# Node statistics of a graph network: centred rows and rows plus bias accumulated by TensorE in PSUM, and target counting by 250 lines of 400 nodes

### What is the reference?

```python
x = _layernorm(x + _L0_gnn_ref(x, edge_attr_48, src, dst, L0_gnn_eps), axis=-1)
x = _layernorm(x + _L1_gnn_ref(x, edge_weight, src, dst), axis=-1)
x = _layernorm(x + _L2_gnn_ref(x, edge_weight1, L2_gnn_weight1, L2_gnn_weight2, L2_gnn_bias1, L2_gnn_bias2, src, dst, edge_type_8), axis=-1)
x = _layernorm(x + _L3_gnn_ref(x, L3_gnn_theta_w, L3_gnn_theta_b, L3_gnn_phi_w, L3_gnn_phi_b, src, dst), axis=-1)
```

### Which lines change?

Counting: the same 100,000 cells are laid out as 250 lines of 400 nodes. The one-hot of the line has 250 columns instead of 128 and is written by four instructions with a per-partition scalar instead of one with two broadcast operands; the one-hot of the place has 400 columns instead of 800. The eight matmuls of a group keep their shape.

Node stage: TensorE, idle there before, forms x minus its mean as two accumulating products (identity times x, and -1/48 times identity times the broadcast row sum), and the rows plus bias likewise, in PSUM; ScalarE squares from PSUM, VectorE scales from PSUM. VectorE's two instructions for the same are gone. The order in VectorE's and ScalarE's bodies is moved by one more chunk, and the squares have buffers of their own.

```diff
-                        nc.vector.tensor_tensor(hot_no[b][:, :, :], steps_h[:, 0:P].unsqueeze(1).to_broadcast([P, T, P]), col(line_no, g).unsqueeze(2).to_broadcast([P, T, P]), ALU.is_equal)
                         dve.wait_ge(s_mark, g + 1)
                         for t in range(T):
-                            last = nc.vector.tensor_scalar(hot_at[b][:, t, :], steps_h[:, :], marks[b][:, t:t + 1], None, ALU.is_equal)
+                            nc.vector.tensor_scalar(hot_no[b][:, t, :], lines_h[:, :], marks[b][:, 0, t:t + 1], None, ALU.is_equal)
+                            last = nc.vector.tensor_scalar(hot_at[b][:, t, :], steps_h[:, :], marks[b][:, 1, t:t + 1], None, ALU.is_equal)
...
-                                last = nc.tensor.matmul(psC[h], hot_no[b][:, t, 0:HP], hot_at[b][:, t, h * HALF:(h + 1) * HALF],
+                                last = nc.tensor.matmul(psC[h], hot_no[b][:, t, h * HP:(h + 1) * HP], hot_at[b][:, t, :],
...
-                        nc.scalar.activation(nq[b][:, :, :], nd[b][:, :, :], ACT.Square).then_inc(s_done, 1)
+                        nc.scalar.activation(split(nq[b]), in_rows(ps[b]), ACT.Square).then_inc(s_done, 1)
...
+                    def center(i, s):
+                        n, b = i * U + s, s % 2
+                        pe.wait_ge(s_nx[s], 32 * i + 32)
+                        wait(pe, s_x2, n - 1)
+                        pe.sem_inc(pe_turn, 1)
+                        for h in range(2):
+                            nc.tensor.matmul(in_rows(ps1[b])[:, h, :, :], ident[0:HP, 0:HP], nx[s][:, h * HR:(h + 1) * HR, :], start=True, stop=False)
+                        pe.wait_ge(s_nm, n + 1)
+                        pe.sem_inc(pe_turn, 1)
+                        for h in range(2):
+                            last = nc.tensor.matmul(in_rows(ps1[b])[:, h, :, :], minus_mean[0:HP, 0:HP], mid(nm[b][:, h * HR:(h + 1) * HR], HR), start=False, stop=True)
+                        last.then_inc(s_c1, 1)
+
+                    def add_bias(i, s):
+                        n, b = i * U + s, s % 2
+                        wait(pe, s_o, n - 1)
+                        pe.sem_inc(pe_turn, 1)
+                        for h in range(2):
+                            nc.tensor.matmul(in_rows(ps2[b])[:, h, :, :], ident[0:HP, 0:HP], bias2c[0:HP, :].unsqueeze(1).to_broadcast([HP, HR, F]), start=True, stop=False)
+                        pe.wait_ge(s_x2, n + 1)
+                        pe.sem_inc(pe_turn, 1)
+                        for h in range(2):
+                            last = nc.tensor.matmul(in_rows(ps2[b])[:, h, :, :], ident[0:HP, 0:HP], wt[s][:, h * HR:(h + 1) * HR, F:2 * F], start=False, stop=True)
+                        last.then_inc(s_c2, 1)
...
-                        nc.vector.scalar_tensor_tensor(out=nd[b][:, :, :], in0=mid(nm[:, :], ROWS), scalar=-1.0 / F, in1=nx[s][:, :, :], op0=ALU.mult, op1=ALU.add).then_inc(s_c1, 1)
...
-                        nc.vector.tensor_tensor(wt[s][:, :, 2 * F:3 * F], nd[b][:, :, :], mid(nr3[:, :], ROWS), ALU.mult).then_inc(s_x3, 1)
+                        nc.vector.tensor_tensor(split(wt[s][:, :, 2 * F:3 * F]), in_rows(ps2[b]), spread(nr3[:, :]), ALU.mult).then_inc(s_x3, 1)
...
-                        ch[4].then(nc.vector.tensor_tensor(wt[s][:, :, F:2 * F], nd[b][:, :, :], mid(nr2[:, :], ROWS), ALU.mult))
-                        nc.vector.tensor_tensor(nd[b][:, :, :], wt[s][:, :, F:2 * F], bias2c[0:HP, :].unsqueeze(1).to_broadcast([HP, ROWS, F]), ALU.add).then_inc(s_c2, 1)
+                        nc.vector.tensor_tensor(split(wt[s][:, :, F:2 * F]), in_rows(ps1[b]), spread(nr2[:, :]), ALU.mult).then_inc(s_x2, 1)
...
-                        part(center, i, s, 0, end)
-                        part(sum3, i, s, 1, end)
-                        part(sum1, i, s, 0, end)
-                        part(third, i, s, 1, end)
-                        part(second, i, s, 0, end)
-                        part(fourth_of, i, s, 1, end)
-                        part(second_rows, i, s, 0, end)
...
+                        part(total, i, s, 0, end)
+                        part(sum1, i, s, 1, end)
+                        part(sum3, i, s, 2, end)
+                        part(second, i, s, 1, end)
+                        part(third, i, s, 2, end)
+                        part(second_rows, i, s, 1, end)
+                        part(fourth_of, i, s, 2, end)
```

More of the change, by code:

```diff
@@ L35 @@
 ROWS = 20
+ROW_LINE, LINES = LINE // 2, 2 * HP
 CHUNKS = LINE // ROWS
@@ L176, in gnn @@
         lneps = sb("lneps", [P, 1])
+        minus_mean = sb("minus_mean", [P, P])
         eps100 = sb("eps100", [P, 1])
@@ L212, in gnn @@
         cr = slots("cr", [P, T, 3], n=2)
-        bank = [ctx.enter_context(nc.psum_tensor(f"bank{b}", [P, GE], F32)) for b in range(8)]
+        banks = ctx.enter_context(nc.psum_tensor("bank", [P, 8, GE], F32))
+        bank = [banks[:, b, :] for b in range(8)]
         def wide(ps, w, n=T):
@@ L333, in gnn @@
         line_no, line_at = fr("line_no", [P, NC]), fr("line_at", [P, NC])
-        steps_h = fr("steps_h", [P, LINE], F16)
+        steps_h, lines_h = fr("steps_h", [P, ROW_LINE], F16), fr("lines_h", [P, LINES], F16)
         fixed = fr("fixed", [P, NC * 5])
@@ L342, in gnn @@
             dr, dp, dn, kind = (sc(n, [NG, GE], I32) for n in ("dr", "dp", "dn", "kind"))
-            at_i, one_i, steps_i = sc("at_i", [NG, GE], I32), sc("one_i", [P, GE], I32), sc("steps_i", [P, LINE], I32)
+            at_i, one_i, steps_i, lines_i = sc("at_i", [NG, GE], I32), sc("one_i", [P, GE], I32), sc("steps_i", [P, ROW_LINE], I32), sc("lines_i", [P, LINES], I32)
             dst, nxt, kind_c, ei, whole_i = (sc(n, [P, NC], I32) for n in ("dst", "nxt", "kind_c", "ei", "whole_i"))
@@ L410, in _ @@
                     nc.gpsimd.iota(at_i[:, :], pattern=[[1, GE]], base=1, channel_multiplier=GE).then_inc(s_ei, 1)
-                    nc.gpsimd.iota(steps_i[:, :], pattern=[[1, LINE]], base=0, channel_multiplier=0).then_inc(s_ei, 1)
+                    nc.gpsimd.iota(steps_i[:, :], pattern=[[1, ROW_LINE]], base=0, channel_multiplier=0).then_inc(s_ei, 1)
+                    nc.gpsimd.iota(lines_i[:, :], pattern=[[1, 2], [2, HP]], base=0, channel_multiplier=0).then_inc(s_ei, 1)
                     nc.gpsimd.iota(ei[:, :], pattern=[[GE, NG + 2], [1, T]], base=1, channel_multiplier=T).then_inc(s_ei, 1)
@@ L443, in _ @@
                             dc.then(ins)
-                    dve.wait_ge(s_ei, 4)
+                    dve.wait_ge(s_ei, 5)
                     nc.vector.tensor_copy(steps_h[:, :], steps_i[:, :])
+                    nc.vector.tensor_copy(lines_h[:, :], lines_i[:, :])
                     nc.vector.tensor_copy(iota1[:, :], one_i[:, :])
@@ L450, in _ @@
                     nc.vector.tensor_scalar(dstc[:, :], dst[:, :], N - 1, None, ALU.min)
-                    dc.then(nc.vector.tensor_scalar(whole_i[:, :], dst[:, :], 1.0 / LINE, None, ALU.mult))
+                    dc.then(nc.vector.tensor_scalar(whole_i[:, :], dst[:, :], 1.0 / ROW_LINE, None, ALU.mult))
                     dc.then(nc.vector.tensor_copy(line_no[:, :], whole_i[:, :]))
-                    dc.then(nc.vector.scalar_tensor_tensor(out=line_at[:, :], in0=line_no[:, :], scalar=-float(LINE), in1=dst[:, :], op0=ALU.mult, op1=ALU.add))
+                    dc.then(nc.vector.scalar_tensor_tensor(out=line_at[:, :], in0=line_no[:, :], scalar=-float(ROW_LINE), in1=dst[:, :], op0=ALU.mult, op1=ALU.add))
                     dc.then(nc.vector.tensor_scalar(over[:, :], line_at[:, :], 0.0, None, ALU.is_lt))
                     dc.then(nc.vector.tensor_tensor(line_no[:, :], line_no[:, :], over[:, :], ALU.subtract))
-                    dc.then(nc.vector.scalar_tensor_tensor(out=line_at[:, :], in0=over[:, :], scalar=float(LINE), in1=line_at[:, :], op0=ALU.mult, op1=ALU.add))
-                    dc.then(nc.vector.tensor_scalar(over[:, :], line_at[:, :], float(LINE), None, ALU.is_ge))
+                    dc.then(nc.vector.scalar_tensor_tensor(out=line_at[:, :], in0=over[:, :], scalar=float(ROW_LINE), in1=line_at[:, :], op0=ALU.mult, op1=ALU.add))
+                    dc.then(nc.vector.tensor_scalar(over[:, :], line_at[:, :], float(ROW_LINE), None, ALU.is_ge))
                     dc.then(nc.vector.tensor_tensor(line_no[:, :], line_no[:, :], over[:, :], ALU.add))
-                    dc.then(nc.vector.scalar_tensor_tensor(out=line_at[:, :], in0=over[:, :], scalar=-float(LINE), in1=line_at[:, :], op0=ALU.mult, op1=ALU.add))
+                    dc.then(nc.vector.scalar_tensor_tensor(out=line_at[:, :], in0=over[:, :], scalar=-float(ROW_LINE), in1=line_at[:, :], op0=ALU.mult, op1=ALU.add))
                     dve.wait_ge(s_first, 32)
@@ L487, in _ @@
                     dve.wait_ge(s_const, 16 * (len(consts) + len(wide_consts) + 13))
+                    nc.vector.tensor_scalar(minus_mean[:, :], ident[:, :], -1.0 / F, None, ALU.mult)
```

(82 more changed lines are left out.)

### Where does the old version spend its time?

The page is one execution under the profiler, slowest core; times in us unless marked ns, Lnnn a source line. Parts: engine busy times, 40 slices in busy tenths (PEclk is TensorE's granted clock), DMA queues, the critical chain, the costliest instruction groups (busy, mean ns, idle before and its releaser), DMA issues. The chain is left out here.

```text
span 4192.2 us, 58139 instructions
## 1 busy us (share of the span) xinstructions
PE 2458.9 (59%) x9282; PEld 1231.0 (29%) x9282; DVE 2826.8 (67%) x7308; ACT 1332.1 (32%) x4703; POOL 2752.0 (66%) x2688
## 2 busy tenths in 40 slices
PE   3730000477775998478564588888873008976554
PEld 2520000233332454222111344444441003333332
DVE  7989999799996787479432477778863225653333
ACT  0023333355553454222110243444431113431111
POOL 4747774577773777677475466667766766647776
PEclk9975555799998998689786698988985559995555
DMA  6947777788886654356322655556642552321111
GB/s 214 405 149 214 220 217 201 189 204 204 208 204 154 182 157 135 90 150 163 85 67 50 141 139 131 138 136 142 144 104 44 155 131 70 73 61 38 37 37 25
DMA packets 513323, 587.90 MB, mean 140 GB/s; under 512 B 222598, under 2 KB 402382, under 8 KB 508182
## 3 DMA queue, kind: packets, MB, share of 16 engines
q1 hardware_dynamic: 365050, 417.75, 32.6%
q0 software_dynamic: 92160, 94.65, 15.3%
q10 hardware_dynamic: 55972, 74.03, 5.5%
HBM read 289.08 MB, written 303.60 MB: 141 GB/s over the span
## 5 line engine op out<-in xcount | busy, mean ns | idle before, releaser
L508 POOL DMA_INDIRECT xdst<-in_x,dstc x400 | 454.9, 1137 | 230.2 <-issue 188.8
L284 POOL DMA_INDIRECT gb<-nodes,ib x400 | 387.4, 968 | 226.6 <-issue 119.8
L268 PE MATMUL bank<-ident,act 128*99 128x128 f32 x400 | 67.6, 294 | 640.1 <-ACT act L910 629.7
L1265 POOL DMA_INDIRECT out<-e_xob,e_ob x256 | 266.2, 1040 | 77.9 <-issue 77.0
L304 PE MATMUL bank<-chosen,rec 128*6 128x512 bf16 x1200 | 298.4, 402 | 0.6 <-ACT packed L901 0.6
L284 POOL DMA_INDIRECT cgb<-layer,ib x160 | 175.5, 1097 | 116.0 <-ACT ib L2397 69.5
L284 POOL DMA_INDIRECT ugb<-nodes,ib x160 | 160.5, 1003 | 132.4 <-issue 78.6
L297 PE MATMUL bank<-l_chosen,l_rec 128*3 128x512 f32 x480 | 242.7, 654 | 0.2 <-DVE l_chosen L291 0.2
L278 PE MATMUL bank<-ident,scan 99*128 99x99 f32 (+2 forms) x1120 | 199.1, 303 | 74.5 <-DVE scan L2165 35.6
L268 PEld LDWEIGHTS bank<-ident,act 128*99 128x99 f32 x400 | 49.3, 172 | 652.2 <-issue 652.2
L278 PEld LDWEIGHTS bank<-ident,scan 99*128 99x128 f32 (+2 forms) x1120 | 156.7, 212 | 253.4 <-issue 253.4
(11 more groups left out here) (332 smaller groups left out, 7122.3 us busy)
## 6 DMA issues: line engine op xcount, KB each, us to landing
nodes<-wt SPq DMA_DIRECT2D x40, 1286.2 KB
lone_rows<-gb ACTq DMA_DIRECT2D x100, 294.0 KB
parents<-zeros SPq DMA_DIRECT2D x21, 960.0 KB, 24.0
upper_rows<-tb SPq DMA_DIRECT2D x100, 194.0 KB
deep_sum<-zeros SPq DMA_DIRECT2D x20, 960.0 KB, 21.3
layer<-zeros SPq DMA_DIRECT2D x20, 960.0 KB, 25.0
kb<-edge_keep SPq DMA_DIRECT2D x100, 192.0 KB
e_lsb<-lone_rows SPq DMA_DIRECT2D x64, 294.0 KB
```

What stands on the lines that cost most here:

```text
L268: last = nc.tensor.transpose(slot(dst_ps[0:w, :], t), rows_sb[:, t, c0:c0 + w], ident[:, :])
L284: yield nc.gpsimd.indirect_dma_start(out=dst[s][:, t, 0:width], out_offset=None, in_=table, in_offset=bass.IndirectOffsetOnAxis(ap=ib[s][: ...
L508: nc.gpsimd.indirect_dma_start(out=xdst[:, k * F:(k + 1) * F], out_offset=None, in_=a["x"], in_offset=bass.IndirectOffsetOnAxis(ap=dstc[:, ...
L1265: nc.gpsimd.indirect_dma_start(out=out, out_offset=bass.IndirectOffsetOnAxis(ap=ob[s][:, t:t + 1], axis=0), in_=xo[s][:, t, :], in_offset= ...
```

### How fast was the old version?

| what | before |
|---|---|
| median of 3 runs | 4199.32 us |
| the profiled execution's own time | 4194.01 us |
| its span in the profile | 4192.2 us |
| PE, DVE, ACT, POOL busy | 59%, 67%, 32%, 66% |
| a matmul of 105x512 float32 in a later stage (line 1314): x384, busy in all, mean of one | 202.0 us, 642 ns |
| granted TensorE clock from 300 to 700 us, in which PE has no instruction | 0.50 |

### What happened to the run time?

Run time went down by 2.3%.

The changed kernel takes 4103.96 us (median of 8 runs, 4095.09 to 4110.50) against 4198.63 us in 8 runs of the kernel before beside it: 94.7 us less, a ratio of 0.9771 with a 95% interval of 0.9760 to 0.9782. The profiled execution took 4104.92 us, its span is 4103.1 us.

The account below looks back on a forecast made before the run. The prediction took VectorE to bound both stages, with GpSimd taking over or sharing the node stage's end; savings of 25 us in counting and 75 us in the node stage gave 4099 us, range 4072 to 4127.

Parts of the forecast that it names:

- both changed stages are closed by barriers: Counting and node stages: each ends at a barrier, so what a stage saves is saved in the whole kernel.
- VectorE binds the counting: Counting stage: VectorE sets the pace, a group every 1.95 us, while TensorE's eight matmuls take 1.54 us.
- a group would come down to 1.6 to 1.75 us: Counting stage, eight shorter compares a group: 20 to 35 us saved over 100 groups, taken as 25 us.
- the node stage loses the two instructions' time: Node stage: two of VectorE's eight large instructions go, 1.16 us each, so 40 chunks lose 93 us.
- Scaling from PSUM: Node stage, VectorE's scalings: reading PSUM may give back a few us of the 93 us.
- The deeper pipeline: Node stage: the pipeline is one chunk deeper, which costs about 10 us.
- the stage's end goes over to GpSimd: Node stage's end: passes from VectorE to GpSimd or both; 272 gathers at 1.515 us leave 412 us, VectorE some 410.
- the low end of 75 to 85 us: Node stage: saving estimated at 75 to 85 us, taken as 75 us with GpSimd close behind VectorE.
- the eight matmuls cost 4 to 5 us a chunk: Node stage, TensorE: eight new matmuls take about 4 to 5 us a chunk at full clock, beside VectorE's work.
- The way to slower: Node stage: TensorE stays at lower clock, chain turns serial at over 13 us a chunk, about 4220 us; slower 0.03.

### Why was the prediction right, and which of its terms were not?

The main cause of the 94.7 us is VectorE's instruction time in the node stage. VectorE set that stage's length before, and the change takes two of its eight large instructions of a chunk away: its busy time in the stage fell from 448.3 to 356.1 us. With both run again, results unused and everything else as changed, the kernel took 4172.1 us against 4104.0 us: 68 us, or 1.70 us for each of 40 chunks. The counting stage gives 13.7 us (4117.7 us with only this stage put back), and about 11 us are left over in the node stage when the two instructions are back: 488.9 us against 499.9 us before.

That the sum of 4099 us came within 5 us of the time is in part luck: counting was put 12 us too high at 25 us, and the node stage 6 us too low at 75 us.

- That both changed stages are closed by barriers, so that their savings add up, was right. The node stage began 12.8 us earlier and became 81.1 us shorter, 94.0 us together, and with the old counting alone its length was the same to 0.7 us.
- That VectorE binds the counting was right, but that a group would come down to 1.6 to 1.75 us, 25 us in all, was the term sized too large in its gain. A group went from 1.95 to 1.80 us; the loop from the first compare to the last took 199.1 us before (50.95 to 250.01) and 186.0 us after (51.16 to 237.17). Successive compares start 0.34 us apart with 800 columns, 0.23 us with 400 and 0.20 us with 250 (medians over the loop): a fixed cost of some 0.13 us stays with each (an estimate, from 0.338 and 0.233), and eight of them stand where there were five instructions. The Trainium skill's page "VectorE: DVE Perf Modes", section "The TRN2 errata — SBUF-src ops pay a fixed extra latency per instruction", states that on trn2 VectorE's instructions that read SBUF are slowed by a fixed cost per instruction and not by a constant factor. The starts in this trace agree: there is a part that does not shrink with the columns.
- That the node stage loses the two instructions' time was right. The 93 us put on it, the sum of single durations, were near to the 92.2 us by which VectorE's busy time fell; what came off again were 10.9 us more of VectorE's idle time, which leaves 81.3 us from its first to its last instruction. Scaling from PSUM, feared to give some back, cost nothing: 1159 ns as before. The deeper pipeline was put at about 10 us and took some 8: a chunk went from 12.12 us (495 VectorE instructions, 20 a chunk, between 300 and 600 us) to 9.89 us, 89 us over 40 chunks, and the stage gained 81.1 us.
- That the stage's end goes over to GpSimd, with gathers at 1.515 us each, is the step that failed, and the reason why the low end of 75 to 85 us was taken. The last gather began at 605.0 us, 55 us before VectorE's last instruction: (605.0 - 254.1) / 271 = 1.29 us each. The old pace was read as a property of the gather, but it belonged to its neighbour. With the same extra load on VectorE from PSUM the gathers took 945 ns, and from two SBUF inputs 990 ns; before, with five such instructions a chunk, 1193 ns. Before, the 165 gathers that started within one of these took 1355 ns on average, the other 107 took 944 ns. Had the gathers kept 1.515 us, GpSimd would have ended at 254 + 412 = 666 us, 5 us behind VectorE, so the error cost little here (an estimate). The Trainium skill's page "SBUF — State Buffer", section "Who interferes with whom", states that a VectorE instruction with two SBUF inputs contends with a GpSimd instruction that reads SBUF, and that the ports they share are an exclusive lock. The traces agree for gathers that start within such an instruction (0.96 us longer with 1.09 us left, 0.40 us longer with 0.52 us left). The same section says of a probe that `tensor_tensor` did not stall a DMA; these gathers were held up by it, and the measurement decides.
- That the eight matmuls cost 4 to 5 us a chunk was too low. Four records stand for two float32 matmuls of 480 columns, each record 0.40 us at the full clock, so a chunk has 16 records and 6.4 us. The estimate took the 384 records of a later stage for 384 matmuls; they are 192.
- The way to slower, that TensorE falls to its lower level and the waits behind its products come out, was not empty. After the change the granted clock was 0.91 between 300 and 600 us, 19 of 40 chunks took 2.19 to 3.54 us for their last product instead of 1.85 (the granted clock was 0.54 and 0.57 in two of these stretches), and VectorE waited 14.7 us in all for the square behind it. With the bias product run twice the clock was 0.99, that wait fell to 4.7 us, the node stage from 418.8 to 409.8 us, and the kernel took 4091.0 us. So this cost about 9 us of the gain, and never made the chunk serial.

What makes up the left-over 11 us was not separated by a run. The traces show where it lies: with the two instructions back VectorE is idle for 28.7 us in the stage instead of 36.0, and busy for 444.4 us instead of 448.3. It waited 12.3 us for squares before and 4.3 us in that run. The new order, which sums a square a chunk later, is the likely reason; no run put the old order back by itself.

### What carries over to other kernels?

Work that moves from a binding engine to an idle one is worth the binding engine's time for it, less the waits that the longer chain brings (here 92 us less 11 us); check those by the granted clock of the engine that took the work. Price short instructions by the distance of their starts, since neighbours overlap (the compares of 250 columns last 0.28 us and start 0.20 us before the next). Before the end of a stage is given to the engine next in line, ask whether that engine's own pace depends on the instructions that go away. Shortening a compare pays only as far as its columns cost, not the instruction.

### What did the runs show of the hardware that was not expected?

- A gather issued by GpSimd takes 0.94 us beside VectorE instructions that read PSUM, and up to 1.90 us when it starts within one that reads two SBUF tensors.
- More matmuls made the kernel faster: 1.6 us of useless product a chunk brought the granted clock from 0.91 to 0.99 and the node stage from 418.8 to 409.8 us.
- ScalarE's square of 125 x 960 takes 962 ns from PSUM and 999 ns from SBUF; VectorE's scaling 1159 ns from either.
